# Halves at the run's end, shorter steps for batch 0, and turned rows awaited by halves

## The edit

Batch 0: VectorE normalises its rows, applies weight and bias and scales to unit length; ScalarE takes its logarithms in steps of two key blocks. Batches 0 and 1: ScalarE finishes angle and squares of half 0 before half 1's angle. All batches: the logits, the inner projection and the slots' FFN wait for each half of their turned rows where they first read it. End: the last state of the last recurrence is added on VectorE by halves, ahead of the gate; the load of batch 7's slots is issued before the store of batch 6's; batch 7's gather, sum, normalisation and store go by halves.

```diff
+        def by_halves(a):
+            return a < 2
+        def on_dve(k, shared):
+            return shared and k == NK - 1
...
-                    part("a_angle", a)
+                    part("a_angle", a, 0)
+                    if by_halves(a):
+                        part("a_square", a, 0)
+                        part("a_square", a, 1)
+                    part("a_angle", a, 1)
...
+            part("last_out", NB - 1)
...   SyncE
                 elif what == "d_ffn":
+                    if b == LAST_LATE:
+                        load_slots(b + 1)
...
+                elif what == "last_out":
+                    for h in range(NC_):
+                        sp.wait_ge(sems["x4_half"], h + 1)
+                        sp.dma_start(out[b:b + 1, h * CH:(h + 1) * CH, :].rearrange("o (k p) d -> p (o k) d", p=P),
+                                     Y2[:, TPC * h:TPC * (h + 1), :]).then_inc(sems["out_stored"], 16)
...   GpSimd
+                if a == 0 and n < 2:
+                    return
...
-                            .then_inc(sems["gathered"], 16)
+                            .then_inc(sems["gathered_2" if b == NB - 1 and t >= TPC else "gathered"], 16)
...   ScalarE
+                    for rows in ((slice(0, 2), slice(2, 4)) if b == 0 else (slice(0, 4),)):
+                        act.wait_ge(sems["clip_done"], raised("clip_done", b, 2 * h + rows.stop // 2))
+                        s.activation(L1[:, h, rows], SC[:, h, rows], ACT.Ln, bias=1.0)
+                        ins = s.activation(L2[:, h, rows], SC[:, h, rows], ACT.Ln, bias=1.0, scale=-1.0)
...   VectorE: the gate of the last recurrence, batch 0's rows, the last batch
+                    dve.wait_ge(sems["scan_done"], raised("scan_done", c, NK))
+                    for h in range(NC_):
+                        cols = slice(h * CH, (h + 1) * CH)
+                        v.tensor_tensor(out=YX[:, d, cols], in0=YX[:, d, cols], in1=HS[:, (NK - 1) % N_H, cols],
+                                        op=ALU.add).then_inc(setup_v, 1)
+                        dve.wait_ge(setup_v, 12 + h)
+                        v.tensor_tensor(out=YX[:, d, cols], in0=YX[:, d, cols], in1=ZS[:, d, cols], op=ALU.mult)\
+                            .then_inc(sems["yz_done"], 1)
...
+                elif n == 5 and a == 0:
+                    norm_out(S1, XL, X, "A", a, 1, "xh_done")
+                    dve.wait_ge(sems["xh_done"], raised("xh_done", a, 1))
+                    v.tensor_tensor(out=XL[:, :, :], in0=XL[:, :, :], in1=per_row(lnw_bc), op=ALU.mult)\
+                        .then_inc(sems["xw_done"], 1)
+                    dve.wait_ge(sems["xw_done"], raised("xw_done", a, 1))
+                    v.tensor_tensor(out=XL[:, :, :], in0=XL[:, :, :], in1=per_row(lnb_bc), op=ALU.add)\
+                        .then_inc(sems["xln_done"], 1)
...
+                elif n == 18 and a == 0:
+                    dve.wait_ge(sems["rn_done"], raised("rn_done", a, 1))
+                    for t in range(NT):
+                        ins = v.tensor_scalar(XL[:, t, :], XL[:, t, :], rn[:, t:t + 1], None, ALU.mult)
+                    ins.then_inc(sems["qn_done"], 1)
...
+                    for h, S in ((0, S1), (1, S2)):
+                        half_sums(h, S)
+                        half_norm(h, S)
...   TensorE
-                pe.wait_ge(sems[xT_done], raised(xT_done, b, 2))
                 for t in range(NT):
+                    if t % TPC == 0:
+                        pe.wait_ge(sems[xT_done], raised(xT_done, b, t // TPC + 1))
...
-                    pe.wait_ge(sems["x2T_done"], raised("x2T_done", b, 2))
...
+                            if what_in == "xs" and k < NC_:
+                                pe.wait_ge(sems["x2T_done"], raised("x2T_done", b, k + 1))
...
-                            pe.wait_ge(sems["xdT_done"], raised("xdT_done", b, 2))
+                            pe.wait_ge(sems["xdT_done"], raised("xdT_done", b, e // TPC + 1))
```

More of the change, by code:

```diff
@@ L252, in build_layer_stack @@
             ("gathered", 16 * NT), ("yF_done", 1),
+            ("gathered_2", 0), ("yF_half", 0), ("vL", 0), ("mv_half", 0), ("rstd_half", 0), ("x4_half", 0),
         ):
@@ L297, in pool_adds @@
         def pool_adds(k, shared):
-            return sum(not on_pe(n, shared) for n in range(k + 1))
+            return sum(not on_pe(n, shared) and not on_dve(n, shared) for n in range(k + 1))
         def pe_adds(k):
@@ L323, in outs @@
                 return (i - 2,) if i >= 2 else ()
-            return (NB - 2, NB - 1)
+            return (NB - 2,)
         def schedule(part):
@@ L404, in turn @@
                 elif has_a:
-                    part("a_square", a, 0)
-                    part("a_square", a, 1)
+                    if not by_halves(a):
+                        part("a_square", a, 0)
+                        part("a_square", a, 1)
                     part("a_square", a, 2)
@@ L512, in load_rest, with load_slots @@
                 sp.wait_ge(slots_zeroed, 16)
+            def load_slots(b):
+                sp.wait_ge(sems["scattered"], raised("scattered", b, 16 * NT))
+                if b == LAST_LATE + 1:
+                    sp.wait_ge(sems["xdT_ps_done"], raised("xdT_ps_done", b - 1, 2))
+                elif b:
+                    sp.wait_ge(sems["yF_done"], raised("yF_done", b - 1, 1))
+                sp.dma_start(XD[:, :, :], slot_x.rearrange("(e p) d -> p e d", p=P))\
+                    .then_inc(sems["slots_loaded"], 16)
             def part(what, b, c=None, a=None, d=()):
@@ L522, in part @@
                 elif what == "d_load":
[L523 to L529, removed]
+                    if b <= LAST_LATE:
+                        load_slots(b)
                 elif what == "d_ffn":
+                    if b == LAST_LATE:
+                        load_slots(b + 1)
                     if b:
@@ L540, in part @@
                                      summed(d1)[:, :, :]).then_inc(sems["out_stored"], 16)
+                elif what == "last_out":
[3 more added lines that the diff above has]
+                                     Y2[:, TPC * h:TPC * (h + 1), :]).then_inc(sems["out_stored"], 16)
             schedule(part)
-            sp.wait_ge(sems["out_stored"], 16 * NB)
+            sp.wait_ge(sems["out_stored"], 16 * (NB + 1))
         @block.gpsimd
@@ L585, in add_state @@
                 d, n_ = k // NS, k % NS
-                if not on_pe(k, shared):
+                if not on_pe(k, shared) and not on_dve(k, shared):
                     pool.wait_ge(sems["clear_done"], raised("clear_done", c, max(k + 1, LEAD)))
@@ L735, in square @@
                 if n == 0:
-                    act.wait_ge(sems["atan_done"], raised("atan_done", b, 2))
+                    act.wait_ge(sems["atan_done"], raised("atan_done", b, 1))
                     s.activation(L1[:, 0], SC[:, 0], ACT.Square, bias=t2_bias[:, 0:1], scale=T2_SCALE)\
@@ L739, in square @@
                 elif n == 1:
-                    act.wait_ge(sems["aA"], raised("aA", b, 5))
+                    act.wait_ge(sems["aA"], raised("aA", b, 4 if by_halves(b) else 5))
                     s.activation(L2[:, 0], L1[:, 0], ACT.Square).then_inc(sems["t4_done"], 1)
                 elif n == 2:
+                    act.wait_ge(sems["atan_done"], raised("atan_done", b, 2))
                     s.activation(L1[:, 1], SC[:, 1], ACT.Square, bias=t2_bias[:, 0:1], scale=T2_SCALE)\
@@ L791, in part @@
                                 norm_out(S2, summed(d1), summed(d1), "D", d1, j - d_norm_at(d, n), "x4_done")
-                        if a is not None and 0 <= j - A_AT - 6 < 4:
+                        if a and 0 <= j - A_AT - 6 < 4:
                             norm_out(S1, XL, X, "A", a, j - A_AT - 6, "xh_done")
@@ L800, in part @@
                                 .then_inc(sems["rn_done"], 1)
-                        if a is not None and 0 <= j - A_AT - 18 < 4:
+                        if a and 0 <= j - A_AT - 18 < 4:
                             unit_rows(a, j - A_AT - 18)
@@ L813, in part @@
                         decay(b, 3)
+                elif what == "last_out":
+                    for h, S in ((0, S1), (1, S2)):
+                        act.wait_ge(sems["mv_half"], h + 1)
+                        rows = slice(TPC * h, TPC * (h + 1))
+                        s.activation(S["lnv"][:, rows], S["mv"][:, rows, 1], ACT.Ln, bias=eps_l[:, 0:1])\
+                            .then_inc(sems["rstd_half"], 1)
+                        act.wait_ge(sems["rstd_half"], 2 * h + 1)
+                        s.activation(S["rstd"][:, rows], S["lnv"][:, rows], ACT.Exp, scale=-0.5)\
+                            .then_inc(sems["rstd_half"], 1)
                 elif what == "log_exp_table":
@@ L823, in part @@
                         act.wait_ge(sems["y_sum_done"], raised("y_sum_done", b - 2, NK))
[L824 to L827, removed]
-                elif what == "a_angle":
[L829 to L835, removed]
```

(59 more changed lines are left out.)

## The computation

```python
# A: scores against 512 normalised keys
x = layernorm(x) * ln_weight + ln_bias
s = clip(l2(x) @ l2(k_weight).T, -1 + 1e-6, 1 - 1e-6)
x1 = layernorm(x_in + l2(power(1 - arccos(s) / pi, 9) @ q_weight) + bias)
# B: 8 experts of 256, top 2, computed densely and weighted by gates
x2 = layernorm(x1 + sum_e gate_e * (relu(x1 @ W1[e] + b1[e]) @ W2[e] + b2[e]))
# C: recurrence over the tokens, 256 channels x 16 states
xs, z = split(x2 @ W_in); xs = silu(conv4(xs) + conv_b)
dt, Bs = softplus(xs @ W_dt + b_dt), xs @ W_x
h = h * exp(-A * dt_t) + Bs_t            # for each token t
x3 = layernorm(x2 + ((sum_n h + D * xs) * silu(z)) @ W_out)
# D: top-1 routing to 8 experts of 512, 128 slots each
slots = place(x3, argmax(x3 @ Wg)); y = gelu(slots @ W1) @ W2
out = layernorm(x3 + gate * y[slot_of_token])
```

## Baseline

| | before |
|---|---|
| median of 3 runs | 1627.74 us (1625.96 to 1631.26) |
| profiled execution | 1621.35 us, span 1619.5 us |
| TensorE busy | 1272.1 us, 79% of the span |
| VectorE busy | 1305.8 us, 81% |
| ScalarE busy | 1017.2 us, 63% |
| GpSimd busy | 782.5 us, 48% |
| granted TensorE clock, mean | 0.871 |

### One profiled run, no edit

The page is one execution under the profiler, slowest core; times in us unless marked ns, Lnnn a source line. Parts: engine busy times, 40 slices in busy tenths (PEclk is TensorE's granted clock), DMA queues, the critical chain, the costliest instruction groups (busy, mean ns, idle before and its releaser), DMA issues.

```text
span 1619.5 us, 16085 instructions
## 1 busy us (share of the span) xinstructions
PE 1272.1 (79%) x5036; PEld 669.3 (41%) x5036; DVE 1305.8 (81%) x2420; ACT 1017.2 (63%) x1359; POOL 782.5 (48%) x478
## 2 busy tenths in 40 slices
PE   2279578958898988888898889797889798766673
PEld 1233253336234832474236623482347333622273
DVE  2533879996999799989999899989998899459712
ACT  3525766775676767687678668686768665455223
POOL 2001026832775276626692577437762667253232
PEclk9679879987899979997999799998999599877776
DMA  8000000000000100001000100010000000000011
GB/s 217 14 0 1 0 14 0 1 1 26 13 1 1 40 12 26 1 19 34 0 26 1 52 1 27 1 43 9 27 1 25 14 0 27 22 17 16 11 49 55
DMA packets 53334, 34.13 MB, mean 21 GB/s; under 512 B 7145, under 2 KB 50072, under 8 KB 53248
## 3 DMA queue, kind: packets, MB, share of 16 engines
q1 hardware_dynamic: 49152, 25.05, 5.6%
q0 software_dynamic: 4096, 8.05, 1.7%
HBM read 20.32 MB, written 13.11 MB: 21 GB/s over the span
## 4 chain that ended last, share of the span: by engine, by line
PE 39%; DVE 20%; issue 19%; ACT 5%; POOL 2%; DMA 0%; DVEq 0%; ACTq 0%; POOLq 0%; SPq 0%
PE PS L1332 8%; PE PS L1353 6%; DVE wide L1040 4%; PE PS L1522 3%; PE PS L1362 3%; PE PS L1477 3%; DVE bst L949 2%; DVE wide L1172 2%; PE PS L1580 2%; PE PS L1509 2%; DVE hidden L1110 2%; PE PS L1400 2%; PE PS L1567 2%; PE PS L1340 2%; DVE Y L1065 2%
## 5 line engine op out<-in xcount | busy, mean ns | idle before, releaser
L1040 DVE TENSOR_TENSOR_SCAN wide<-wide,PS 128x1024 f32<-128x1024 f32 x256 | 584.3, 2282 | 19.8 <-ACT wide L730 10.4
L593 POOL TENSOR_TENSOR XS<-XS,wide 128x1024 f32<-128x1024 f32 x242 | 483.6, 1998 | 198.0 <-DVE clear_of L1051 190.1
L730 ACT ACTIVATE wide<-DT,nega 128x1024 f32<-128x1024 f32 x256 | 290.6, 1140 | 35.8 <-DVE wide L1040 30.7
L1332 PE MATMUL PS<-XT,w1b_s 128*128 128x512 f32 x512 | 309.4, 689 | 0.0
L1353 PE MATMUL PS<-hidden,w2b_s 128*128 128x512 f32 x512 | 270.4, 611 | 1.1 <-DVE hidden L1110 1.1
L772 ACT ACTIVATE hidden<-PS,b_s 128x512 f32<-128x512 f32 x256 | 174.6, 683 | 148.0 <-DVE hidden L1110 87.7
L1110 DVE TENSOR_TENSOR hidden<-hidden,PS 128x512 f32<-128x512 f32 x256 | 168.8, 668 | 49.1 <-PE PS L1340 46.2
L1353 PEld LDWEIGHTS PS<-hidden,w2b_s 128*128 128x128 f32 x512 | 96.5, 194 | 120.6 <-issue 110.9
L1362 PE MATMUL PS<-bs3T,sel_bs 48*128 48x512 bf16 x512 | 109.1, 429 | 40.4 <-DVE wide L1040 38.5
L635 POOL TENSOR_TENSOR DT<-DT,hidden 128x1024 f32<-128x1024 f32 x16 | 37.7, 2358 | 186.8 <-DVE bs L1263 168.5
L1332 PEld LDWEIGHTS PS<-XT,w1b_s 128*128 128x128 f32 x512 | 85.1, 202 | 77.3 <-issue 71.4
(11 more groups left out here) (197 smaller groups left out, 2213.1 us busy)
## 6 DMA issues: line engine op xcount, KB each, us to landing
X<-_attn_hidden_states_dram SPq DMA_DIRECT2D x8, 512.0 KB, 4.0
XD<-slot_x SPq DMA_DIRECT2D x8, 512.0 KB, 5.0
slot_y<-Y SPq DMA_DIRECT2D x8, 512.0 KB, 3.2
out_dram<-Y SPq DMA_DIRECT2D x7, 512.0 KB, 3.6
w1d_s<-in_L_ffn_W_dram SPq DMA_DIRECT2D x1, 2048.0 KB
w2d_s<-in_L_ffn_W_dram SPq DMA_DIRECT2D x8, 256.0 KB
w1b_s<-in_L_ffn_W_dram SPq DMA_DIRECT2D x1, 1024.0 KB
w2b_s<-in_L_ffn_W_dram SPq DMA_DIRECT2D x8, 128.0 KB
```

The lines of the kernel that those rows point to most:

```text
L593: g.tensor_tensor(out=YX[:, d, :], in0=YX[:, d, :], in1=HS[:, k % N_H, :], op=ALU.add)\
L730: s.activation(dA[:, k % N_A, :], DT[:, d, :], ACT.Exp, scale=nega[:, d, n_:n_ + 1])\
L1040: v.tensor_tensor_scan(HS[:, k % N_H, :], dA[:, k % N_A, :], flat(PS[:, bank:bank + 2, :]), 0.0, ALU.mult, ALU.add)\
L1332: m.matmul(PS[:, Z0 + j % 2, :], w1b_s[:, e, f * P:(f + 1) * P], XT1[:, h * CH:(h + 1) * CH], start=True, stop=True).then_inc(sems["z_ps_d ...
```

## A guess before measuring

Batch 0's serial chain before the first steady turn and the end, where every microsecond lies on the path, were taken to bound the gain: 7.9 + 1 + 10.3 = 19 us off 1627.7, so 1608.5 us, range 1602 to 1614.

## Measured

Change in run time: -1.5%.

The changed kernel takes 1603.47 us (median of 4 runs, 1598.88 to 1610.67) against 1626.85 us before (4 runs, 1620.97 to 1631.26): 23.4 us less, ratio 0.9854 with a 95% interval of 0.9813 to 0.9895. Single runs of one kernel lie over 10 us apart, so what follows reads stages in the traces, and medians only beside them.

What follows compares the result with a forecast made beforehand.

Steps and rivals of the forecast that it cites:

- early load: At the end, last slots' load issued once its scatter has landed, not behind the previous batch's store: about 2.9 us earlier.
- last gather: At the end, half of sums, statistics and normalisation under the gather, rest on VectorE: 4.1 of 8.6 us remain, 4.5 off.
- batch 0: Serial chain before the first steady turn: normalising, order of halves, unit rows and first logits together save about 7.9 us.
- finer waits at the end: At the run's end, logits by halves save 0.85 us and the FFN's first half another 0.85 us.
- batch 1: Batch 1 gains nearly nothing from the halves, perhaps 1 us from the earlier inner projection.
- steady turns: Six middle turns: inner projection starts up to 0.85 us earlier but waits for VectorE's copies; nothing counted.
- low end of its range: Before the last FFN, TensorE idles less and may run first products at the faster rate: total below 1608.5, down to 1602.
- The addition on VectorE: At the end, dropping GpSimd's last addition saves about 1.2 us.
- Normalising the rows and applying weight and bias: In batch 0, 3.18 us on ScalarE and twice 2.34 on GpSimd become about 4.6 on VectorE: about 3.7 us saved.
- The order of half 0 before half 1: In batch 0, half 1's power no longer waits for VectorE, which starts half 0 earlier: about 2.9 us saved.
- unit rows on VectorE and logits by halves: In batch 0, unit rows on VectorE and first logits by halves give about 1.3 us.
- 3.87 us wait: In a steady turn, the inner projection's third product waits 3.87 us for VectorE's copies, queued behind the logarithm differences.

## Review

### Why the prediction was right, and which of its terms were mis-sized

The forecast was 1608.5 us, 19 us less, from both ends of the run; measured were 1603.47 us, 23.4 us less. Direction and places held; sizes did not all hold, and that the total came within about 5 us is partly luck. The early load gave 5.7 us more than forecast and the last gather 0.8 more, while batch 0 gave 1.8 less and the finer waits at the end about 1.4 less. The middle, for which 1 us at batch 1 and nothing in the steady turns was forecast, came out 0.7 and 0.1 us shorter in this pair of profiles; but the stretch over the steady turns to the last scan took 1288.5 to 1295.2 us in seven profiles, of the kernels before and after and of five variants.

**Main cause.** The run's end, where one batch is left and each engine waits for the next, gave most of the gain. With the end's parts alone (batch 0, the order of the angle and the waits as before) the time from the last output projection to the end of the span was 76.5 us, as in the full change (76.4), against 90.6 us before. Two parts of it make nearly all: putting the load of the last slots back behind the store lengthened it by 8.57 us, and of the 5.29 us saved behind the last gather 4.08 were lost when the last batch was again awaited, normalised and stored whole, still on VectorE.

**The early load was mis-sized.** The forecast gave 2.9 us for issuing the last slots' load before the store; measured were 8.6. Two things were left out of that term. The load could go earlier than assumed: the last scatter had been issued 32.0 us after the output projection began, before as after, and the load now went out at 33.2, 5.1 us ahead of its place behind the store (38.3); it landed as the FFN ahead of it was through. And TensorE no longer fell to its lower clock: with the load put back it stood idle for 6.34 us, its granted clock was 0.50 (1.2 GHz) in the next 6 us and 16 products took 3.78 us; in the changed kernel it stood 0.37 us, the clock stayed at 1.00 (2.4 GHz) and they took 2.05. The forecast named this only as a reason for the low end of its range; it is worth 2.4 us here. The Trainium skill, "TensorE: Matmul & The Clock Gate", section "What's actually happening", says that the lower rate is the default and that activity lifts it; the traces agree (0.50 after the idling, 1.00 without it). The overlap has no slack. In a run whose end was the same program and where only GpSimd's addition for batch 0 was delayed, the load went out 1.4 us later; TensorE stood 2.80 us, the 16 products took 3.55 us at a granted clock of 0.55, and the stretch was 79.1 us instead of 76.4.

**Half by half behind the last gather.** Forecast 4.5 us, measured 5.3, of which 1.2 come from normalising on VectorE instead of ScalarE and 4.1 from the halves: the forecast did not count that the last store is half as long (from the end of normalising to the end of the span 2.7 us, 3.6 us before).

**The addition on VectorE.** Forecast 1.2 us at the last recurrence, measured 1.26 (4.77 to 3.51 us from the last scan's end to the output projection).

**The head fell short, by a collision.** For batch 0 the forecast was 7.9 us, the trace shows 6.1. Normalising the rows and applying weight and bias were to save 3.7 us on VectorE and saved 1.7 (from the end of the rows' inverse roots to their squares: 8.45 to 6.75 us). With GpSimd's addition of the attention bias put behind VectorE's addition, the latter took 1.23 us instead of 3.25 and the same stretch was 4.73 us, a saving of 3.72. So VectorE is fast enough, and what took the gain back was the addition that GpSimd ran at the same time. The Trainium skill, "SBUF — State Buffer", section "SBUF: two separate sides", states that a VectorE instruction with two inputs in SBUF and a GpSimd instruction that reads SBUF share a pair of ports, which one of them holds as an exclusive lock for the whole instruction. The trace fits that: GpSimd's addition was drawn out as well (3.27 us, 2.34 when it came later), and VectorE's ended 1.1 us after it, about its own length. The order of half 0 before half 1 gave 2.5 us of the 2.9 forecast (from the first angle step to half 1's power: 16.14 to 13.63 us); unit rows on VectorE and logits by halves gave 1.6 where 1.3 were forecast. The logarithms in steps of two key blocks, which had no term, gained only 0.1 us from the first score product to the first angle step (15.24 to 15.15), since the score products took 10.19 us instead of 8.76.

**The waits by halves.** TensorE waited for each half of the turned (transposed) rows instead of both. In the steady turns nothing was forecast and nothing came: the shortest full turn of each trace is 172.9 to 173.4 us with whole waits and 173.0 to 173.3 with halves. The reason given, that the inner projection then waits for VectorE's copies anyway, held; only the 3.87 us wait stands ahead of its fifth product and not its third, since the trace records two matmuls for each of the first four. At the end 0.85 us for the logits and 0.85 for the FFN were forecast; with whole waits put back everywhere the end was only 0.3 us longer, which is less than the 2.7 us by which two profiles of the same end differ. The FFN's first product came 0.48 us earlier. The logits' gain was taken back by the output projection ahead of them, which took 6.27 to 6.49 us in the four traces with waits by halves and 5.46 in the three without (granted clock 0.57 to 0.60 against 0.69); why is open.

### What to carry to other kernels

Where only one chain of work is left, at a run's head and end, look first for transfers that wait in a queue behind one that they don't need, and for work that can be done while a gather is still running; price an idle stretch of TensorE ahead of matmuls with the slower products behind it as well, and ask how much slack the transfer has that is to remove it. When a step moves from GpSimd to VectorE to be faster, look at what GpSimd then starts beside it. In stages where another engine holds up the next step, a finer wait gains nothing.

### What the runs showed of the hardware that was not expected

Runs of one kernel scatter by more than 10 us (before: 1619.01 to 1637.02 us in 12 runs), and a full steady turn took 172.9 to 179.0 us. Windows at the head of the same turn (batch 5's gates on), each with its length, busy times of TensorE (matmuls, then weight loads), VectorE, ScalarE and GpSimd, granted clock, transfers' share and GB/s; first the changed kernel (turn 178.9 us), then before (173.1 us):

```profile
920.50:932.50 12.00, 11.42 (x25) 3.44 (x26) 10.15 (x9) 8.84 (x10) 10.30 (x5) 0.50 0.01 1
932.50:944.50 12.00, 12.00 (x26) 3.61 (x25) 8.89 (x10) 5.17 (x6) 5.99 (x3) 0.74 0.00 0
```

```profile
928.50:940.50 12.00, 11.44 (x32) 3.81 (x33) 11.58 (x12) 8.79 (x11) 10.96 (x6) 0.72 0.01 1
940.50:952.50 12.00, 12.00 (x34) 4.05 (x32) 12.00 (x13) 8.34 (x10) 8.84 (x5) 1.00 0.00 0
```

With the same program part and TensorE busy for over 11 of the first 12 us in both, the granted clock was 0.50 in the one and 0.72 in the other, then 0.74 and 1.00, and VectorE was held up with it (19.0 us busy of 24 against 23.6). The whole turn is 5.8 us longer, as much as a whole term of the forecast. In the seven traces the seven full turns whose first 12 us ran at 0.50 took 177.8 to 179.0 us, and the other 21 took 172.9 to 175.9. The late rise fell on batch 5's turn in all five traces that have the changed start of the run, in two of them on batch 3's as well, and on no full turn in the other two; with one profile of each kernel it is not shown whether the change brings it about, nor why the clock rose late. A gain of 2 us can be seen here only in its stage, not in the median.
